# Second attention: one transpose for a half group's maxima, and the second half's rows sent first

### What does this kernel compute?

```python
def _L1_attn_ref(x, attn_qkvw, attn_qkvb, attn_ow, attn_ob):
    HEADS = 32
    B, S, H = x.shape
    hd = H // HEADS
    scale = 1.0 / np.sqrt(hd)
    qkv = x @ attn_qkvw + attn_qkvb
    qkv = qkv.reshape(B, S, 3, HEADS, hd)
    q = jnp.transpose(qkv[:, :, 0], (0, 2, 1, 3))
    k = jnp.transpose(qkv[:, :, 1], (0, 2, 1, 3))
    v = jnp.transpose(qkv[:, :, 2], (0, 2, 1, 3))
    scores = jnp.einsum('bhqd,bhkd->bhqk', q, k) * scale
    probs = jax.nn.softmax(scores, axis=-1)
    ctx = jnp.einsum('bhqk,bhkd->bhqd', probs, v)
    ctx = jnp.transpose(ctx, (0, 2, 1, 3)).reshape(B, S, H)
    return ctx @ attn_ow + attn_ob
...
x = x + _layernorm(_L1_attn_ref(_layernorm(x, axis=-1), L1_attn_attn_qkvw, L1_attn_attn_qkvb, L1_attn_attn_ow, L1_attn_attn_ob), axis=-1)
```

### What was edited?

The tile of rows becomes 128 partitions by 32 instead of 32 by 128, and one transpose over 128 partitions (32x32 blocks, each turned in its place) fills it instead of four. A row of 512 maxima then lies in sixteen pieces of 32, spread over four blocks of partitions, and eight copies put the 16 rows into the stack instead of four; the semaphore counts follow. The order of the columns in the joined maxima goes from (p c t) to (c p t). In the SyncE queue, the copies of a group's second half come ahead of the shares of the group before and of the reload of a stack.

```diff
-        rows = [sb(f"rows{i}", [32, P]) for i in range(NHALF)]
+        rows = [sb(f"rows{i}", [P, 32]) for i in range(NHALF)]
...
             def put_max(g, half):
                 sp.wait_ge(rows_ready, NHALF * g + half + 1)
-                for head in range(4):
-                    p, c = divmod(head, 2)
-                    row = 64 * p + PARTS
-                    sp.dma_start(q_stack[g % DEPTH][row:row + 1, c, half * BANK:(half + 1) * BANK].bitcast(F32),
-                                 rows[half][4 * head:4 * head + 4, :]).then_inc(rows_in[half], 16)
+                for c in range(2):
+                    to = q_stack[g % DEPTH][PARTS:P:64, c, half * BANK:(half + 1) * BANK].bitcast(F32)
+                    by_quarter = to.rearrange("p (t k q) -> p t k q", t=4, k=4)
+                    for k in range(4):
+                        first = 32 * k + 8 * c
+                        sp.dma_start(by_quarter[:, :, k, :], rows[half][first:first + 8, :]).then_inc(rows_in[half], 16)
...
             for g in range(1, GROUPS):
+                put_max(g, 1)
                 shares.put(sp, g - 1, 1, out, out_taken)
                 if DEPTH <= g + 2 < GROUPS:
                     reload_stacks(g + 2, range(2))
-                put_max(g, 1)
                 shares.spread_inverse(sp, g - 1, 1)
...
-                    pe.wait_ge(rows_in[half], 16 * 4 * (g + 1))
+                    pe.wait_ge(rows_in[half], 16 * 8 * (g + 1))
...
-                nc.vector.tensor_tensor(minus_max[half][:, 0:16].rearrange("q (p c t) -> q t c p", p=2, c=2),
+                nc.vector.tensor_tensor(minus_max[half][:, 0:16].rearrange("q (c p t) -> q t c p", p=2, c=2),
                                         halves[:, :, :, 0, :], halves[:, :, :, 1, :], ALU.min).then_inc(max_joined, 1)
...
-                wait(dve, rows_in[half], 16 * 4 * (b // NHALF))
-                for k in range(4):
-                    quarter = slice(32 * k, 32 * k + 32)
-                    last = nc.vector.transpose(rows[half][:, quarter], minus_max[half][quarter, :])
-                last.then_inc(rows_ready, 1)
+                wait(dve, rows_in[half], 16 * 8 * (b // NHALF))
+                nc.vector.transpose(rows[half][:], minus_max[half][:]).then_inc(rows_ready, 1)
```

### What did one profiled run look like?

The page is one execution under the profiler, slowest core; times in us unless marked ns, Lnnn a source line. Parts: engine busy times, 40 slices in busy tenths (PEclk is TensorE's granted clock), DMA queues, the critical chain, the costliest instruction groups (busy, mean ns, idle before and its releaser), DMA issues. The chain is left out here.

```text
span 1590.7 us, 22409 instructions
## 1 busy us (share of the span) xinstructions
PE 1490.5 (94%) x8030; PEld 981.2 (62%) x8030; DVE 1022.9 (64%) x2013; ACT 821.9 (52%) x1487; POOL 292.1 (18%) x276
## 2 busy tenths in 40 slices
PE   6866999999999999999979999898999999999998
PEld 4645777676667777768868888786553333333355
DVE  5754666666666666655643433463788998899646
ACT  5324666666666666652222121223317777787854
POOL 2762111111121111100000000003310244342221
PEclk9987999999999999999979999999999999999999
DMA  4142122122121221126212110106630444430001
GB/s 140 54 183 86 57 93 68 66 69 66 64 70 64 71 99 45 31 87 197 100 53 77 62 60 20 53 5 169 185 54 5 68 82 81 82 67 15 17 12 53
DMA packets 63170, 116.57 MB, mean 73 GB/s; under 512 B 12830, under 2 KB 32414, under 8 KB 61774
## 3 DMA queue, kind: packets, MB, share of 16 engines
q1 hardware_dynamic: 62708, 114.23, 24.5%
q10 hardware_dynamic: 288, 0.79, 0.3%
q0 software_dynamic: 64, 0.11, 0.0%
HBM read 82.78 MB, written 29.66 MB: 71 GB/s over the span
## 5 line engine op out<-in xcount | busy, mean ns | idle before, releaser
L2019 DVE TENSOR_REDUCE ah_minus_half<-ah_ring 128x1 f32<-128x512 f32 x512 | 321.9, 680 | 59.8 <-PE ah_ring L1925 58.4
L995 DVE CUSTOM_DVE_ANT_0 mh_score<-mh_score,mh_mask 128x128 f32<-128x128 f32 (+7 forms) x256 | 195.9, 765 | 181.1 <-PE mh_score L806 181.0
L1989 ACT ACTIVATE ah_probs<-ah_score 128x1024 f32<-128x1024 f32 x256 | 248.6, 1023 | 69.7 <-PE ah_score L1942 69.0
L916 ACT ACTIVATE mh_probs<-mh_score,mh_minus_max 128x128 f32<-128x128 f32 (+7 forms) x256 | 189.8, 741 | 40.0 <-DVE mh_minus_max L995 35.9
L1925 PE MATMUL ah_ring<-ah_k_stack,ah_q_stack 48*128 48x512 f32 x512 | 178.5, 463 | 13.0 <-DMA ah_k_stack<-qk_scratch 4.3
L1925 PEld LDWEIGHTS ah_ring<-ah_k_stack,ah_q_stack 48*128 48x128 f32 x512 | 78.9, 187 | 172.8 <-DVE ah_minus_half L2019 160.0
L1070 POOL TENSOR_TENSOR h_lo<-mh_pe,h_hi 64x512 fp32r<-64x512 f32 x64 | 81.9, 1279 | 458.9 <-ACT h_hi L902 455.3
L1942 PE MATMUL ah_score<-ah_q_stack,ah_k_stack 49*128 49x512 f32 x512 | 155.3, 443 | 6.0 <-DMA ah_q_stack<-ah_rows 4.3
L804 PE MATMUL mh_score<-shared,h_hi 128*128 128x512 f32 (+3 forms) x384 | 151.9, 396 | 2.9 <-ACT mh_probs L916 2.9
L1957 PE MATMUL ah_mix<-ah_probs,ah_v 128*32 128x512 f32 x1024 | 139.7, 618 | 0.6 <-ACT ah_probs L1989 0.6
L806 PE MATMUL mh_score<-shared,h_lo 128*128 128x512 f32 (+3 forms) x384 | 132.9, 346 | 0.0
(11 more groups left out here) (238 smaller groups left out, 2895.9 us busy)
## 6 DMA issues: line engine op xcount, KB each, us to landing
mh_w<-in_w_pairs SPq DMA_DIRECT2D x16, 896.0 KB, 5.5
x<-in_w_inner SPq DMA_DIRECT2D x14, 768.0 KB, 4.1
pe_scratch<-fr_pe_out SPq DMA_DIRECT2D x4, 2048.0 KB, 6.6
mh_pe<-pe_scratch SPq DMA_DIRECT2D x16, 512.0 KB, 3.9
mh_spread<-inverse_scratch SPq DMA_DIRECT2D x64, 128.0 KB, 2.8
a_scratch<-mh_mixed SPq DMA_DIRECT2D x32, 256.0 KB, 2.4
x<-a_scratch SPq DMA_DIRECT2D x8, 1024.0 KB, 6.3
qk_scratch<-ai_ring SPq DMA_DIRECT2D x32, 256.0 KB, 2.6
```

The source lines that it names most:

```text
L916: nc.scalar.activation(probs[:, s % 2, 0:width], score_ps[s % 2][:, base:base + width], ACT.Exp, bias=minus_max[:, s % 4:s % 4 + 1], scale ...
L995: nc.vector.tensor_tensor_reduce(out=scores, in0=scores, in1=mask[:, S - width:S], scale=-1.0, scalar=3e38, op0=ALU.add, op1=ALU.min, accu ...
L1989: nc.scalar.activation(probs[:, 2 * (u % 2) + c, :], score_ps[c][:].rearrange("p e n -> p (e n)"), ACT.Exp, scale=MHA_SCALE).then_inc(prob ...
L2019: nc.vector.reduce_max(minus_half[:, m:m + 1], ring[:, m % 3, :], AX.X, negate=True).then_inc(max_taken, 1)
```

### How fast was the old version?

| | us |
|---|---|
| median of 3 executions (1588.86 to 1597.08) | 1592.31 |
| the profiled execution | 1592.52 |
| its span | 1590.7 |
| TensorE matmul busy over the span | 1490.5 (94%) |
| VectorE busy | 1022.9 (64%) |
| ScalarE busy | 821.9 (52%) |

### What happened to the run time?

Faster: a run takes 1.1% less time than it did.

The changed kernel takes 1575.70 us (median of 4 executions, 1574.00 to 1577.16) against 1592.53 us before: a ratio of 0.9888, 95% interval 0.9848 to 0.9929, so 17 us less. The forecast was 1583 us.

What follows compares the result with a forecast made beforehand. No single engine was taken to set the pace: TensorE's ring of score maxima and VectorE's reductions release each other. Savings of 5 + 5 less 1 us cost gave 9 us off 1592.3, so 1583 us, range 1575 to 1591.

Steps and rivals of the forecast that it cites:

- both savings: Second attention: less VectorE time for transposes, 5 us, and no TensorE wait for late rows of maxima, 5 us.
- Sent ahead of shares and reloads, the waits of 4.3 us and VectorE's pause go: 5 us.: SyncE queue, groups 1 to 4: rows sent early land units before use, ending TensorE's 4.3 us wait and VectorE's pause.
- One transpose takes 0.2 us, 0.63 us saved each time, and half of it counts: 5 us.: VectorE, per half group: one transpose replaces four taking 0.83 us; sixteen times 0.63 us is 10 us, half counted.
- 322 us of reductions for nearly the whole stretch: Second attention: 512 VectorE reductions of 0.68 us are 322 us, nearly all of it, with idle fractions of a microsecond between.
- VectorE catches up behind it: After the transposes VectorE does four reductions in a row, so only half of its 10 us saving was counted.
- 12 reloads ahead make the rows late.: SyncE queue: row copies issued behind a full set of stack reloads land late; TensorE waits 4.3 us in all.
- Eight copies at 0.63 us each, hidden except at the end: 1 us.: SyncE queue: four more copies add 2.5 us per half group, hidden in a mostly idle queue except in the last group.
- 1501.5 us of the forecast: Last group: rows ready only at 1497 us, their copies ending near 1501.5 us, with group 6's shares waiting behind.
- The strongest way to the other side: 128-byte copies much slower, VectorE and tail waiting 3 us at each of four places, savings halved: 1599 us; slower 0.07.
- The 1 us at the end: Last group: the last half's scores start 0.5 us late and the tail, needing group 7's first share, 0.5 us.

### Why was the prediction wrong?

It forecast 1583 us, 9 us less, with 1575 to 1591 us as range. The median of the first measurement, 1575.7 us, lies just inside the edge of the range, and the gain of 17 us is nearly twice what was forecast. The direction and both savings were right. **The main cause of the outcome: with the rows sent early no wait for them is left, and a late row costs about twice the wait that is seen, partly since TensorE's clock falls with it; and with the rows early, one transpose in place of four counts for 0.49 us per half group, not for half of 0.63 us.** The new order alone took the kernel from 1594.9 to 1585.4 us, and the transpose and the copies on top of it took it to 1575.7 and 1577.2 us. Split another way, 11 us are less work and waiting at equal clock (the forecast had 9 us), and 6 us are a higher clock, for which the forecast had nothing. Both figures are estimates, from the relation of time to mean granted clock over all executions: 1554.6 us before and 1543.5 us after at full clock, and 0.75 us for each of the 7.9 us by which the clock shortfall differs (0.9676 and 0.9723 as mean clocks).

- **"Sent ahead of shares and reloads, the waits of 4.3 us and VectorE's pause go: 5 us." The step that failed.** It priced a late row at the wait that the trace shows for it. As time at full clock the 5 us were right: with the new order alone the kernel stood 4.5 us lower. But its median fell by 9.5 us, from 1594.9 to 1585.4 us (by 7.5 us against the median of all 58 executions of the kernel before). In the kernel before, the two longer waits, 1.71 and 1.79 us, were each followed by 3.4 us at half clock, and nothing in the forecast priced that. The control was to put late rows back into two groups of the changed kernel: two waits, 3.8 us together, cost 7.9 us (1585.0 against 1577.2 us), and the mean clock fell from 0.9715 to 0.968. Two other groups did the same: 4.7 us of waits, 8.3 us (1583.7 against 1575.4 us).

  How much of the excess is clock stays open in part. In the traces the costliest late row was one whose wait was only 1.46 us, with 13.7 us of half clock: 6.8 us in all. But two late rows without a half clock, with waits of 0.47 and 1.26 us, also cost 1.3 and 1.0 us beyond them, and the two stretches of 3.4 us in the kernel before account, at 0.75 us for each us of shortfall, for 2.6 of the 6 us. The forecast could have seen it: in the trace before, the granted clock of the stretches 1310 to 1350 and 1350 to 1390 us, where the longer waits lay, read 0.96, and 1.00 in the others from 1230 to 1520 us; these two are missing from the table of stretches of the profile before. The Trainium skill, TensorE: Matmul & The Clock Gate, Part 1, says that the clock is set by how busy the engine has been of late; by that a wait has a price beyond its length, and the traces agree: the mean clock of 0.968 against 0.9715 above.
- **"One transpose takes 0.2 us, 0.63 us saved each time, and half of it counts: 5 us."** The duration was right (0.201 us), the share was too low. From the start of the turn to the next reduction it is 0.12 us instead of 0.77 us. With the order already changed, going from four transposes to one is worth 6.6 us at full clock (1550.1 to 1543.5 us) and 9 us between the medians (1585.4 against 1575.7 and 1577.2 us). Three kernels gave VectorE more to do per half group than the changed one: three further transposes 0.28 us, the four old transposes in the new order 0.65 us, four transposes of a quarter of the partitions each 0.75 us. They cost 0.18, 0.49 and 0.64 us: the first 0.10 to 0.16 us are swallowed, which I put down to the ring of three banks without having tried another ring, and the rest counts about in full. The step also took 322 us of reductions for nearly the whole stretch; 261 us of them lie in the 307 us from 1190 to 1497 us, and the others before it. "VectorE catches up behind it" was read from four reductions in a row; but VectorE, busy 0.92 of the time in stretches without late rows, has hardly anything to catch up in.
- **The two savings were added as if they were independent.** They are not: the transpose and the copies alone gained nothing (1595.1 against 1594.9 us), since late rows then made TensorE wait 5.5 us instead of 4.3 us, and the clock fell with it (0.9645). Rows that come at a fixed time behind the reload turn a faster ring into a longer wait. At full clock the order alone gives 4.5 us, the transpose and the copies alone 1.6 us, and both together 11.1 us.
- **"12 reloads ahead make the rows late."** Right. With the rows behind the shares but ahead of the reload the kernel takes 1575.9 and 1575.4 us, as with the rows ahead of both.
- **"Eight copies at 0.63 us each, hidden except at the end: 1 us."** The eight copies take 4.4 us, 0.55 us each, and TensorE has no wait for them. (1497 us and eight copies of 0.63 us also give 1502 us, not the 1501.5 us of the forecast; nothing hangs on it.) The strongest way to the other side, that small copies are much slower to issue or land, did not occur. The 1 us at the end is neither shown nor refuted: with the rows behind the shares the kernel is 1.0 us faster at full clock, about the uncertainty of that difference.

### What carries over to other kernels?

A wait of TensorE has two prices: its length, and the clock behind it. Here waits of 1.5 to 2.7 us cost about twice their length, so look at the granted clock in short stretches around each wait before pricing it. Where two engines release each other through a short ring, an insertion on the busier one is free only up to a little slack, here 0.10 to 0.16 us per half group, and counts about in full beyond; and a saving there is worth nothing while a copy held up behind others stands further on, so remove the late copy first. Small urgent copies belong ahead of bulk reloads in a queue, even at twice their number.

### What did the runs show of the hardware?

**Transposes of a quarter of the partitions do not overlap, those over all of them do.** Four of 32x32, each starting on another 32 partitions, follow one another at 0.20 us; of four over 128 partitions each started 0.10 us behind the last. When the outputs, too, lie in four quarters, the reduction behind them starts 0.10 us later still. This is VectorE of the kernel with the new order alone, where the outputs all start at partition 0 (0.77 us to the next reduction, against 0.87 us in the kernel whose outputs lie in four quarters):

```profile
1264.84 0.83 DVE L2037 STREAM_TRANSPOSE ah_rows<-ah_minus_max 32x32 f32<-32x32 f32 x4
1265.61 2.43 DVE L2019 TENSOR_REDUCE ah_minus_half<-ah_ring 128x1 f32<-128x512 f32 x4
```

The Trainium skill, VectorE: DVE Perf Modes, "Two Vector instructions with no wait between them", describes just this: an instruction is held until all earlier ones have finished when its input starts in another group of 32 partitions than the last input read from that memory, or its output than the last output written to it. The traces agree in all three forms, and it makes one transpose worth more than its fewer instructions suggest: 0.65 us saved, not the 0.3 us that four overlapping ones would leave.

**The clock at the start of the attention varies by itself.** In every trace TensorE falls to half clock when the second attention begins, at 1188 to 1195 us, for 3.4 to 20.5 us, in nearly the same code up to there. The length differs for one kernel too: 6.8 and 10.2 us in the two traces of the changed kernel. The first half group takes 20.7 to 27.0 us accordingly. Most of the scatter between executions of a kernel, 1584 to 1608 us for the one before, goes with the mean clock. What sets the length of that stretch was not tested.
